# The low parts of the first FFN pass: from GpSimd to VectorE

### Which function is being tuned?

```python
mod = (_silu(L0_c) @ L0_wmod).reshape(L0_c.shape[0], 6, 1, -1)
sa, ca, ga, sb, cb, gb = (mod[:, i] for i in range(6))     # ga, gb: pushed away from zero
h = _layernorm(x) * (1 + ca) + sa
x = x + ga * _L0_attn_ref(h, ...)    # selective scan: 1024 channels x 16 states, 2048 tokens
#   dA = exp(dt * A); dBx = dt * B * x;  h_t = dA_t * h_(t-1) + dBx_t;  y_t = sum_n h_t * C_t  + D * x
h = _layernorm(x) * (1 + cb) + sb
x = x + gb * _L0_ffn_ref(h, ...)     # gate, up: 1024 -> 2752, down: 2752 -> 1024, each with a rank-16 LoRA
#   hidden = silu(gate) * up;  out = down(hidden)
```

### Which lines change?

The 24 subtractions move from GpSimd's list to VectorE's. On both lists they stand ahead of the pieces of the unit before the one that needs them; on VectorE's, the readout (`used`) of the unit before that comes first.

```diff
@@ semaphores
-        v_acc = sem("mod_row_summed")
+        v_acc, v_lo = sem("mod_row_summed"), sem("pass_lo_ready")
-        g_prep, g_lo, g_hc, ...
+        g_prep, g_hc, ...
@@ sync: store_otf, load_raw; tensor: unit
-                sp.wait_ge(g_lo, OTF.index(u) + 1)
+                sp.wait_ge(v_lo, OTF.index(u) + 1)
-                    pe.wait_ge(g_lo, OTF.index(u) + 1)
+                    pe.wait_ge(v_lo, OTF.index(u) + 1)
@@ vector
+            def lo_in_pass(u):
+                s, w = u % HI_SLOTS, lo_cols(u)
+                dve.wait_ge(a_hi, u + 1)
+                if u >= HI_SLOTS:
+                    dve.wait_ge(pe_unit, u - HI_SLOTS + 1)
+                    if u - HI_SLOTS in OTF:
+                        dve.wait_ge(d_kept_late, 16 * (OTF.index(u - HI_SLOTS) + 1))
+                else:
+                    dve.wait_ge(d_kept[s], 16 * len(range(s, NPREP, HI_SLOTS)))
+                V.tensor_tensor(wlo[:, s, 0:w], raw[:, u % RAW_SLOTS, 0:w], whi[:, s, 0:w].bitcast(F32), ALU.subtract).then_inc(v_lo, 1)
...
                     if UNITS[u][:2] == ("down", len(PARTS) - 1) and UNITS[u][2] == 0:
                         lora_low(c)
+                    if g + 1 in OTF:
+                        lo_in_pass(g + 1)
                     for p in PIECES[c][u]:
                         piece(p)
@@ gpsimd: the same function, with pool and G, is taken out
-                    if g + 1 in OTF:
-                        lo_in_pass(g + 1)
                     for p in PIECES[c][u]:
                         piece(p)
```

More of the change, by code:

```diff
@@ L396, in build @@
         v_used, v_hlo = sem("unit_used"), sem("lora_lo_ready")
-        g_prep, g_lo, g_hc, g_add, g_ini = sem("prep_lo_ready"), sem("pass_lo_ready"), sem("state_c_ready"), sem("y_added"), sem("y_started")
+        g_prep, g_hc, g_add, g_ini = sem("prep_lo_ready"), sem("state_c_ready"), sem("y_added"), sem("y_started")
         g_h2, g_hlo = sem("h2_lo_ready"), sem("hidden_lo_ready")
@@ L548, in load_raw @@
                     if g - RAW_SLOTS in OTF:
-                        sp.wait_ge(g_lo, OTF.index(g - RAW_SLOTS) + 1)
+                        sp.wait_ge(v_lo, OTF.index(g - RAW_SLOTS) + 1)
                 sp.dma_start(shaped(raw[:, g % RAW_SLOTS, 0:w], src), src).then_inc(d_raw[g % RAW_SLOTS], 16)
@@ L1286, in piece @@
                         add(c, n)
[L1288 to L1297, removed]
             def after(c, u):
```

### What did one profiled run look like?

One profiled execution on the slowest core, in us unless ns is written; L12 is line 12 of the kernel. 1 busy time (PEld: TensorE's weight loads), 2 busy tenths in 40 slices (PEclk: granted clock), 3 DMA queues, 4 the chain that ended last, 5 costly groups with the idle time before them and its releaser, 6 DMA issues.

```text
span 2400.6 us, 34580 instructions
## 1 busy us (share of the span) xinstructions
PE 2085.1 (87%) x11700; PEld 1888.9 (79%) x11700; DVE 1446.0 (60%) x2118; ACT 1430.1 (60%) x2798; POOL 1545.0 (64%) x960
## 2 busy tenths in 40 slices
PE   6587754877778989979999989999989999999999
PEld 3243334877767888868999978999979999999998
DVE  4665676767665688755778756678757775211111
ACT  3776766767655677665676655676656565532332
POOL 1576668988867876857876857876859897100000
PEclk9798877999889999989999999999999999999999
DMA  8777634666757677656666656666658777787785
GB/s 334 259 267 229 187 122 154 230 224 227 240 177 256 201 248 238 219 195 237 198 237 226 212 188 242 194 239 225 215 189 263 257 240 267 232 279 260 252 273 197
DMA packets 156032, 547.89 MB, mean 228 GB/s; under 512 B 17104, under 2 KB 29648, under 8 KB 152784
## 3 DMA queue, kind: packets, MB, share of 16 engines
q1 hardware_dynamic: 155856, 545.68, 68.0%
HBM read 498.32 MB, written 47.30 MB: 227 GB/s over the span
## 4 chain that ended last, share of the span: by engine, by line
PE 53%; DVE 16%; ACT 13%; issue 8%; POOL 5%; DMA 4%; SPq 0%; DVEq 0%; ACTq 0%; POOLq 0%
PE FP L762 43%; DVE ring L1168 7%; PE FP L650 4%; DVE ring L1053 3%; POOL ring L1284 2%; ACT SC L831 2%; PE FP L679 2%; ACT whi L990 2%; ACT sqb L950 2%; DVE FP L1143 1%; DMA raw<-w_gu 1%; POOL y L1257 1%; PE FP L786 1%; PE FP L624 1%; PE FP L628 1%
## 5 line engine op out<-in xcount | busy, mean ns | idle before, releaser
L1284 POOL TENSOR_TENSOR ring<-ring,c_row 128x736 f32<-128x736 f32 (+2 forms) x372 | 621.6, 1671 | 350.7 <-ACT hst L848 350.2
L762 PE MATMUL FP<-xhi,whi 128*128 128x368 f32 (+2 forms) x2160 | 713.0, 330 | 106.6 <-ACT dtb L955 27.3
L831 ACT ACTIVATE SC<-dtb,aneg 128x368 f32<-128x368 f32 (+2 forms) x768 | 409.3, 544 | 529.7 <-DVE ring L1168 525.2
L762 PE MATMUL FP<-xhi,wlo 128*128 128x368 f32 (+2 forms) x2160 | 703.7, 326 | 0.0
L762 PE MATMUL FP<-xlo,whi 128*128 128x368 f32 (+2 forms) x2160 | 703.6, 326 | 0.0
L1168 DVE TENSOR_TENSOR_SCAN ring<-SC,hst,ring 128x368 f32<-128x368 f32 (+1 forms) x640 | 579.7, 947 | 6.5 <-ACT SC L831 6.5
L1257 POOL TENSOR_TENSOR y<-y,ring 128x736 f32<-128x736 f32 (+1 forms) x320 | 555.0, 1734 | 13.7
L762 PEld LDWEIGHTS FP<-xhi,whi 128*128 128x128 f32 x2160 | 422.9, 196 | 120.7 <-ACT whi L990 66.0
L990 ACT ACTIVATE whi<-raw 128x1024 fp32r<-128x1024 f32 (+2 forms) x408 | 409.1, 1009 | 145.0 <-PE FP L786 69.7
L762 PE MATMUL FP<-hhi,whi 128*128 128x368 f32 (+5 forms) x1188 | 393.1, 331 | 66.2 <-POOL hlo L1305 46.6
L762 PEld LDWEIGHTS FP<-xlo,whi 128*128 128x128 f32 x2160 | 421.9, 195 | 1.1
(11 more groups left out here) (106 smaller groups left out, 2236.4 us busy)
## 6 DMA issues: line engine op xcount, KB each, us to landing
wlo<-lo_scratch SPq DMA_DIRECT2D x249, 576.0 KB, 4.4
raw<-w_gu SPq DMA_DIRECT2D x249, 512.0 KB, 5.0
raw<-w_dn SPq DMA_DIRECT2D x107, 448.0 KB, 4.1
wlo<-lo_scratch SPq DMA_DIRECT2D x91, 448.0 KB, 3.9
raw<-w_dn SPq DMA_DIRECT2D x53, 512.0 KB, 4.5
wlo<-lo_scratch SPq DMA_DIRECT2D x51, 512.0 KB, 4.0
raw<-w_gu SPq DMA_DIRECT2D x44, 576.0 KB, 4.7
lo_scratch<-wlo SPq DMA_DIRECT2D x44, 576.0 KB, 6.4
```

The source lines that it names most:

```text
L762: last = mm(out, w, x, start=(start and k == 0 and e == 0), stop=(stop and k == n - 1 and e == 2))
L831: A(decays(c, n, a), tile_of(dtb, c, i), ACT.Exp, scale=aneg[:, i * NS + s:i * NS + s + 1]).then_inc(a_da[a], 1)
L1284: G.tensor_tensor(buf, buf, over_pair(c_of(k)), ALU.mult).then_inc(g_hc, 1)
```

### How fast was the old version?

| | before |
|---|---|
| time, median of 3 runs | 2396.12 us (2391.91 to 2397.71) |
| the profiled execution: own time, span | 2402.57 us, 2400.6 us |
| busy in the span: PE, DVE, ACT, POOL | 87%, 60%, 60%, 64% |
| the 24 low parts of the first pass (L1297, POOL) | 379.3 to 719.1 us, median 2614 ns each |
| the same 24 by width | 15 of 1152 columns at 2642 ns, 5 of 896 at 2092, 3 of 1024 at 2349, 1 of 560 at 1408: 58.5 us |
| the 48 of the first stretch (L1267, POOL) | 116.8 us, mean 2434 ns |
| in the first pass: multiply by C (L1284, 320 tokens) | 57 of 1566 ns |
| in the first pass: adding to y (L1257, 320 tokens) | 58 of 1563 ns |

### Did it help?

New time over old: 1.0099, so slower.

| | before | after |
|---|---|---|
| time, median of 5 runs, us | 2397.71 (2391.91 to 2402.62) | 2420.87 (2416.65 to 2425.0) |
| after over before | | 1.0099, 95% interval 1.0076 to 1.0122 |
| span of the profiled execution | 2400.6 | 2422.1 |
| LoRA copy `ts` (L997) of the first and of the second pass | 388.3 and 736.3 | 385.8 and 757.9 |
| from the second of these to the end of the span | 1664.3 | 1664.2 |

The kernel is 23 us slower, about 1%. The last two rows of the table, from one profiled execution of each, place it: from one `ts` copy to the next, about the length of the first FFN pass, the kernel before takes 348.0 us and the changed one 372.1. Ahead of it the changed kernel is 2.5 us faster, behind it the two agree within 0.1 us.

The account below looks back on a forecast made before the run. It took the first FFN pass to be held up by TensorE waiting for GpSimd, the fullest engine, and later passes to be bound by TensorE. Some 40 us saved, 20 us given back: 2396 - 20 = 2376 us, range 2350 to 2402.

Parts of the forecast that it names:

- TensorE waits for GpSimd's low part: First FFN pass: TensorE's largest idle, 68.7 us in 17 waits, was laid to GpSimd reaching the low part after its scan work.
- Of the 68.7 us some 40 should vanish: TensorE, first FFN pass: some 40 us of idling saved, as the low part no longer queues behind scan groups on GpSimd.
- 46 us for VectorE, of which 0.7 us each is blocking by GpSimd; GpSimd falls to 271 us: First-pass load: 24 low parts at 1.2 us work plus 0.7 us blocking take VectorE from 233 to 279; GpSimd falls from 300.
- VectorE's 46 us and its waits for ScalarE come back in part, say 20 us: VectorE in the scan chain: its added work and waits for ScalarE's rounded weights were to cost some 20 us of the gain.
- the load is even: First FFN pass after the change: busy time was to be spread evenly over the engines, none above 80%.
- The way that was named to the other side: VectorE halts before each low part, 1.5 us 24 times; with its 46 us this outweighs 40 saved: some 2410 us; slower 0.20.

### Why was the prediction wrong?

The main cause of the loss: on VectorE the 24 subtractions cost more than GpSimd's relief brings. They stand one unit ahead in VectorE's list, at a place where VectorE, in order, must wait for ScalarE to round the weights, and VectorE carries the scans. Three differences between runs give the sizes. With the subtractions cut to 16 columns each on GpSimd, the kernel before went from 2398.84 to 2376.39 us, a gain of 22.4 us. The same 16 columns on VectorE gave 2401.99 us, 25.6 us more for the place. The full width there gave 2420.87 us, 18.9 us more for the work. These add up to the loss by construction, within the 1 us between sets; that the place and the work are two causes is shown by taking each away alone. Cutting the work left 2401.99 us, moving it behind the unit's pieces 2401.47, each close to the kernel before.

Most of the place's price went with VectorE's standing for the rounding, which was 38.5 us in the first pass of the changed kernel: with 16 columns each, moving them behind the unit's pieces cut the standing from 39.3 to 1.8 us and the time by 15.2 us, net of what TensorE then waits longer for the later low part. The same waits on VectorE with no work behind them, GpSimd making the low parts as before, cost 9.7 us. In the other 10.4 us of the place, TensorE's wait for the later low part and the blocking of VectorE by GpSimd were not taken apart.

The prediction point by point:

- "TensorE waits for GpSimd's low part": right for 11 of the 17 waits, which end right behind one. They make 36.6 of the 68.7 us.
- "Of the 68.7 us some 40 should vanish", as the first term of the sum: too large as time. With the low parts cut to 16 columns on GpSimd that row fell by 38 us, to 31.0, and the time by 22.4. TensorE's wait for rounded weights rose from 14.1 to 25.0 us, and GpSimd's for kept states from 41.7 to 71.2. In the changed kernel itself the row fell by only 14 us. A total of waits is what the last releaser held up; the next is often close behind. This term is 17.6 of the 43 us between the change that was forecast, 20 us faster, and the one measured, 23 us slower.
- "46 us for VectorE, of which 0.7 us each is blocking by GpSimd; GpSimd falls to 271 us": near in size. The 24 took 44.3 us, GpSimd fell to 262.9. Cut to 16 columns, each still took 0.70 us in the mean against 0.18 at the least, so some 0.5 us of each was blocking.
- "VectorE's 46 us and its waits for ScalarE come back in part, say 20 us": this is the step that failed, and the larger miss. The standing had no size of its own in this term. It was 38.5 us beside 44.3 us of work, and of the two together 44.5 us came back: 25.6 for the place and 18.9 for the work. Even with the first term as forecast, that turns the gain into a loss. The reason given was that the load is even, with no engine above 80%. VectorE was indeed busy for only 75% of the pass, but that says nothing about a chain which alternates between two engines. The scan's inputs come from ScalarE, ScalarE's next decays wait for the scan, and whatever VectorE does or waits for in between is added to the loop unless the loop has slack. The trace before had shown the loop: ScalarE was busy 231 us of 351 and stood 95.4 us for the scan, most of its idle time. After the change it stood 130.1 us.
- The way that was named to the other side, VectorE standing 1.5 us 24 times for ScalarE and for the last store, was what happened: 38.5 us over 24 is 1.6 us, all but 0.8 us of it for ScalarE. Its price of some 2410 us does not follow from its own terms, 36 and 46 us against 40, which give 42 us of loss; 23 were measured. It was read as a risk, though VectorE's and ScalarE's lists, laid side by side, show the halt: ScalarE rounds for the unit at the end of its pieces, VectorE asks for it ahead of its next ones. What the halt costs they do not show.

### What carries over to other kernels?

When work moves to another engine, its waits move too. Ask not only what the instruction costs there, but what the engine will stand for at that place, and whether it is in a loop with the engine that it waits for; then try it later in that engine's list, which here brought back 19.4 of 23 us but no gain over the kernel before, as TensorE then waits for it. Value the relief of a full engine by a run in which the work is cut to almost nothing: here a wait of 68.7 us and 58 us of work were worth 22.4 us (5.3 us of the work were left), and that is about the most that the move could bring before anything was paid on the other side.

### What did the runs show of the hardware?

A VectorE subtraction of 16 columns, 0.18 us at its shortest, took up to 1.32 us. The timeline of the first pass, with these on VectorE one unit ahead:

```profile
554.91 1.56 POOL L1297 TENSOR_TENSOR ring<-ring,c_row 128x640 f32<-128x640 f32 x1
555.18 1.32 DVE L1219 TENSOR_TENSOR wlo<-raw,whi 128x16 fp32r<-128x16 f32 x1 [0.25 <-ACT whi L854]
```

The GpSimd instruction was already running and ended at 556.47, the VectorE one at 556.50. So do nearly all: 23 of the 24 end within 0.1 us behind the end of a GpSimd instruction, and the one that does not took 0.18 us. In the run with 16 columns at the later place the 6 that met no GpSimd instruction took 0.15 to 0.18 us. VectorE took turns with GpSimd and did not slow down by sharing; the GpSimd instruction above took the 1.56 us that such a one takes in the kernel before. With the full width on VectorE the delay goes both ways: GpSimd's `hlo` subtractions took 1009 ns in the mean, against 740 in the kernel before and 738 with 16 columns on VectorE, and its 58 additions to `y` of 320 tokens took 1734 ns against 1563, 10 us in the pass. By the Trainium skill, page "SBUF — State Buffer", section "Who interferes with whom", a VectorE instruction with two SBUF inputs contends with a GpSimd instruction that reads SBUF; the port pair that they share is an exclusive lock, and the order of issue decides who blocks. These end times agree with that. VectorE's scans of 320 tokens, whose decays lie in PSUM, took 865 ns in the mean in the changed kernel and 867 before, and the shortest with decays of 320 or 368 tokens took 850 and 853, so blocking can have added little to them.
